# An audio tower on one core: expert choice and top-six experts with every projection in three single-pass products, routing shares through DRAM, and deeper buffers

## The chip, the cores and the metric

One of the eight cores of a Trainium2 chip runs the whole network in one launch. The metric is the device time of one execution in microseconds, the median over several executions. The engines named below are TensorE (PE, its weight loads PEld), VectorE (DVE), ScalarE (ACT), GpSimd (POOL) and SyncE (SP), which here only issues DMAs.

## The reference

The input is 16 sequences of 256 tokens, 128 channels each after the embedding: N = 4096 tokens, cut into 8 tiles of 512. Five stages follow one another, each with residual and layer norm: a convolutional stage, a two-way state-space mixer, **expert choice**, talking-heads attention, and **top-six experts**. The change touches the two in bold:

```python
# expert choice: each of 8 experts takes its 1024 strongest tokens
probs = softmax(x @ Wr)                            # (8, tokens)
chosen, w = top_k(probs_of_expert, 1024)
y[chosen] += w * (gelu(x[chosen] @ W1[e] + b1[e]) @ W2[e] + b2[e])    # 128 -> 512 -> 128
# top-six experts, 64 of width 64, and one shared expert of width 256
scores = x @ w_gate.T;  share = softmax of the 6 largest, 0 for the others
y = sum_e share[:, e] * ((silu(x @ w1[e].T) * (x @ w3[e].T)) @ w2[e])
y += (silu(x @ w_sg.T) * (x @ w_su.T)) @ w_sd.T
```

## The kernel before

Everything lies channels by tokens in SBUF: XT holds x turned, R the residual in token rows. Both stages compute all experts for all tokens and multiply by a weight that is zero where an expert doesn't take a token. Each engine has its own list of instructions, written out by hand in one function per stage, and waits on semaphores; there is no scheduler, so the text's order is the order.

**Products.** A float32 matmul goes through TensorE in two slower passes. The kernel writes some of them as three matmuls in the format fp32r instead: a value is split into a high part (a cast to fp32r) and a low part (value less high part), and high×high + high×low + low×high is summed in PSUM. "Split" below always means that pair of operations, cast and subtract.

**`expert_choice_stage`** (L1187). A *group* g = 8T + e is one expert e on one tile T. Per group, `hid` makes four blocks f of the hidden layer in PSUM (PH), three fp32r matmuls each (L1368 to L1370); ScalarE's `gelu` (L1480) writes the block to `hb`, two buffers; `out` (L1381) multiplies it by W2 in plain float32 and sums over f in PO. VectorE's `weigh` (L1567 or L1569) multiplies the result by the token weights `wb`, `add` (L1580) sums over experts. GpSimd splits W1 (L1322, L1324) and x (L1312 to L1317). The token weights come from a search on VectorE: 30 steps (`search`, L1527 to L1536), each a count of tokens over a threshold, a tiny matmul (L1397) and a select. TensorE runs two blocks of `hid` and `out` (`early`) between two steps, so groups 0 to 15 are computed while the weights are still unknown; ScalarE puts the first 24 results aside in `u` (`keep_out`). After the search the weights go to DRAM and come back broadcast over the partitions (`wb`, 2 MB a tile, L1285), and VectorE catches up on tiles 0 to 2. `turn` and `back` transpose a finished tile for residual and norm.

**`experts_stage`** (L2133). A *chunk* c is two experts of width 64, so 128 hidden rows: 32 chunks (PAIRS) and 2 for the shared expert, 34 a tile. Per chunk TensorE's `up` makes P1 = w1·x and P3 = w3·x, three fp32r matmuls each, and for the 32 pairs a tenth one, PW = pick·parts, which spreads the routing shares of the two experts over their 128 rows (L2302); `down` (L2312 to L2314) adds three matmuls into PO. ScalarE: `silu` (L2368). VectorE: `product` hx = s1·P3 (L2483) and `weigh` hf = hx·PW (L2491). ScalarE's `hidden_high` casts (L2375) and GpSimd's `hidden_low` subtracts (L2236). All of these tiles have two buffers, and `up` runs two chunks ahead of `down`:

```python
for c in range(CH):
    up(T, i, c + 2)      # or the first chunks of the next tile
    down(T, c)
    ...
```

The next tile's routing (scores, the eight largest, mask, softmax on ScalarE, weights, transpose, `gate_split`) is put between chunks 8 and 21 in pieces: `gate_top` after chunk 10, `gate_mask` after 12, `gate_weights` after 16, `gate_split` after 21. During tile 0 the expert weights stream in as 8 pieces of 3 × 272 KB; VectorE splits each (`split_piece`, L2468 and L2470), and a DMA for a piece waits until the piece before it is split.

Of the kernel before, what the change touches and what calls it, by code (L numbers as in the profile page):

```python
# [15 lines left out]
B = 16  # L16
# [1175 lines left out]
def expert_choice_stage(nc, a, R, XT, ident, w_dram):  # L1192
# [8 lines left out]
    STEPS = 2  # L1201
    with ExitStack() as ctx:
# [4 lines left out]
        xb = [m.sb(f"e_xb{i}", [P, TOK]) for i in range(2)]  # L1207
# [3 lines left out]
        w2 = m.sb("e_w2", [P, E, FC, P])  # L1211
# [5 lines left out]
        LT = m.sb("LT", [P, 2, E, B])  # L1217
        V = m.sb("V", [P, L])
        pr = m.sb("pr", [P, L])
        junk = m.sb("junk", [P, L])  # L1220
        gt = m.sb("gt", [P, L])
        eq = m.sb("eq", [P, L])
        cum = m.sb("cum", [P, L])
# [14 lines left out]
        hb = [m.sb(f"hb{i}", [P, FC, TOK]) for i in range(2)]  # L1238
        u = [m.sb(f"e_u{i}", [P, E, TOK]) for i in range(2)]
        part = [m.sb(f"part{i}", [P, TOK]) for i in range(2)]  # L1240
        acc = m.sb("acc", [P, TOK])
# [4 lines left out]
        ln = m.sb("eln", [P, SUB, P])  # L1246
# [11 lines left out]
                 "consts zero_cur off_ready w1_loaded w_high w_split x_copied x_high x_split").split()  # L1258
# [12 lines left out]
        def _(sp):  # L1271
# [7 lines left out]
            sp.dma_start(w2[:, :, :, :], a["e_w2"]).then_inc(s["w2_loaded"], 16)  # L1279
# [9 lines left out]
            load(0, 0)  # L1289
            load(1, 1)  # L1290
# [6 lines left out]
        def _(pool):  # L1297
# [9 lines left out]
            def split_x(T, i):  # L1307

                if not isinstance(T, int) or T >= 2:
                    pool.wait_ge(s["hid_done"], FC * E * (T - 1))  # L1310
                apart(pool)
                nc.gpsimd.tensor_copy(xb[i][:, :], XT[:, bass.ds(T * TOK, TOK)]).then_inc(s["x_copied"], 1)  # L1312
                pool.wait_ge(s["x_copied"], T + 1)
                apart(pool)
                nc.gpsimd.tensor_copy(xh[i][:, :], xb[i][:, :]).then_inc(s["x_high"], 1)
                pool.wait_ge(s["x_high"], T + 1)
                nc.gpsimd.tensor_tensor(xl[i][:, :], xb[i][:, :], xh[i][:, :], ALU.subtract).then_inc(s["x_split"], 1)  # L1317

# [1309 lines left out]
```

## Time and profile before

| | us |
|---|---|
| median of 3 runs | 3440.2 (3436.17 to 3471.31) |
| the profiled execution | 3457.35 |
| its span in the trace | 3455.6, mean granted clock 0.958 |
| expert choice, from its first load to its last instruction | 1707 to 2154 |
| top-six experts | 2727 to 3455.6 |
| TensorE busy over the span | 3044.5 (88%) |
| VectorE, ScalarE, GpSimd busy | 2349.1, 1711.8, 1731.2 |

An idle time in brackets behind a row names who ended it. TensorE's matmul rows overlap, so the pace is the distance between the starts of two rows and not their duration. A plain float32 matmul appears as two records.

### The profile page before, as it was taken

To read this page: it belongs to the slowest core of one execution; us is meant where nothing else is said; L and a number is where in the kernel's file an instruction comes from. 1 tells how busy PE (TensorE), PEld (TensorE's weight loads), DVE (VectorE), ACT (ScalarE), POOL (GpSimd) and SP (SyncE) were. 2 spreads that over 40 slices of the span, in tenths; PEclk is the share of its full clock that TensorE was granted. 3 is DMA by queue.
4 is the path that set the end of the run, shared out by engine and by line. 5 is a ranking of instruction groups with operands and counts; after the bars stand their busy time and mean duration, and the time that the engine had idled before them with its cause. 6 is when DMAs were issued, how large, how long until landed. Compare 5 with 4: busy or idle time off the path is not lost. (4 is left out here: it accounts for less than half of the span.)

```text
span 3455.6 us, 38314 instructions
## 1 busy us (share of the span) xinstructions
PE 3044.5 (88%) x11767; PEld 1827.3 (53%) x11767; DVE 2349.1 (68%) x4079; ACT 1711.8 (50%) x3038; POOL 1731.2 (50%) x1385
## 2 busy tenths in 40 slices
PE   8788888378989898898699998899999689999999
PEld 3334444223333343333366665677777567777777
DVE  1588888659999999999534322566565576666665
ACT  0355555155656556565145443555555335554544
POOL 0588888247776777777511000123233235555555
PEclk9899999679999999999799999899999899999999
DMA  1000000022122111211204220433334110000000
GB/s 31 0 5 10 5 10 1 4 75 74 74 74 74 66 70 74 74 72 64 75 0 99 49 49 6 158 111 135 130 115 147 41 39 4 4 4 4 4 4 7
DMA packets 69578, 176.29 MB, mean 51 GB/s; under 512 B 5673, under 2 KB 43434, under 8 KB 56706
## 3 DMA queue, kind: packets, MB, share of 16 engines
q1 hardware_dynamic: 69378, 173.84, 15.6%
q8 instruction: 100, 1.64, 0.2%
q14 instruction: 100, 0.82, 0.1%
HBM read 137.51 MB, written 36.31 MB: 50 GB/s over the span
## 5 line engine op out<-in xcount | busy, mean ns | idle before, releaser
L753 POOL TENSOR_TENSOR hc<-hs,Cs 128x1024 f32<-128x1024 f32 x256 | 603.4, 2360 | 272.6 <-DVE hs L1123 264.6
L1123 DVE TENSOR_TENSOR_SCAN hs<-dA,dbx 128x1024 f32<-128x1024 f32 x256 | 584.6, 2284 | 21.1 <-ACT dA L1047 2.0
L2236 POOL TENSOR_TENSOR x_hl<-x_hf,x_hh 128x512 fp32r<-128x512 f32 x272 | 351.5, 1293 | 355.3 <-ACT x_hh L2375 354.7
L868 PE MATMUL PY<-hc,ident 128*128 128x512 f32 x1024 | 493.2, 604 | 12.4 <-POOL hc L753 10.5
L1047 ACT ACTIVATE dA<-dl,negA 128x510 f32<-128x510 f32 x512 | 339.9, 714 | 318.6 <-DVE hs L1123 318.0
L1117 DVE TENSOR_TENSOR dbx<-du,dbx 128x1024 f32<-128x1024 f32 x256 | 309.0, 1207 | 46.0 <-PE dbx L860 45.4
L2483 DVE TENSOR_TENSOR x_hx<-x_s,xP 128x512 f32<-128x512 f32 x256 | 175.7, 686 | 216.1 <-PE xP L2296 169.3
L2368 ACT ACTIVATE x_s<-xP 128x512 f32<-128x512 f32 x272 | 162.7, 598 | 286.5 <-PE xP L2287 285.8
L868 PEld LDWEIGHTS PY<-hc,ident 128*128 128x128 f32 x1024 | 195.6, 192 | 182.1 <-issue 131.6
L1763 POOL TENSOR_TENSOR th2s<-th,ri 128x256 f32<-128x256 f32 x128 | 79.2, 619 | 383.8 <-DVE ri L2064 383.5
L1480 ACT ACTIVATE hb<-ePH,e_b 128x512 f32<-128x512 f32 x256 | 175.6, 689 | 180.3 <-PE ePH L1370 180.0
L860 PE MATMUL dbx<-rows,pick 96*128 96x512 bf16 x512 | 158.2, 391 | 93.5 <-DVE hs L1123 92.4
L1381 PE MATMUL ePO<-hb,e_w 128*128 128x512 f32 x512 | 237.4, 592 | 0.0
L1963 ACT ACTIVATE ex<-aPS,nm 128x256 f32<-128x256 f32 x256 | 119.3, 471 | 187.1 <-DVE nm L2058 187.1
L2375 ACT ACTIVATE x_hh<-x_hf 128x512 fp32r<-128x512 f32 x272 | 170.1, 625 | 54.2 <-DVE x_hf L2491 52.4
L265 PE MATMUL PO<-g,w 128*128 128x512 f32 x384 | 186.2, 623 | 2.9 <-ACT g L367 2.3
L2491 DVE TENSOR_TENSOR x_hf<-x_hx,xPW 128x512 f32<-128x512 f32 x256 | 176.0, 687 | 11.8 <-POOL x_hl L2236 3.5
L256 PE MATMUL PH<-y,w 128*128 128x512 f32 x384 | 177.3, 598 | 0.9 <-ACT y L349 0.9
L860 PEld LDWEIGHTS dbx<-rows,pick 96*128 96x128 bf16 x512 | 38.1, 99 | 257.9 <-DVE hs L1123 152.2
L367 ACT ACTIVATE g<-PH,b 128x512 f32<-128x512 f32 x192 | 118.1, 686 | 113.2 <-PE PH L256 113.2
L2069 DVE TENSOR_TENSOR al<-aPA,ah 128x512 fp32r<-128x512 f32 x128 | 87.8, 686 | 110.2 <-ACT ah L1969 109.9
L483 DVE SCALAR_TENSOR_TENSOR cv<-HP,dww,cv 128x512 f32<-128x512 f32 x192 | 154.1, 803 | 6.8
(295 smaller groups left out, 6857.0 us busy)
## 6 DMA issues: line engine op xcount, KB each, us to landing
Cs<-state_outputs SPq DMA_DIRECT2D x64, 1024.0 KB, 4.7
head_dots<-dots SPq DMA_DIRECT2D x32, 1024.0 KB, 4.4
by_head<-head_dots SPq DMA_DIRECT2D x32, 1024.0 KB, 4.8
wb<-token_weights SPq DMA_DIRECT2D x8, 2048.0 KB, 14.2
x_raw<-in_x_w SPq DMA_DIRECT2D x24, 272.0 KB, 3.0
w<-in_tok_w SPq DMA_DIRECT2D x16, 192.0 KB, 2.5
wb<-in_e_w SPq DMA_DIRECT2D x1, 2048.0 KB, 7.8
e_w<-in_e_w SPq DMA_DIRECT2D x1, 2048.0 KB, 13.0
```

The source lines that it names most:

```text
L256: mm = nc.tensor.matmul(PH[:, f, :], w1[wi][:, f * P:(f + 1) * P], y[t % 2][:, :], start=True, stop=True)
L265: mm = nc.tensor.matmul(PO[:, :], w2[wi][:, f, :], g[t % 2][:, f, :], start=(f == 0), stop=(f == FC - 1))
L753: nc.gpsimd.tensor_tensor(hc[n % NHC][:, :, :], hs[n % NHS][:, :, :], Cs[k % 2][:, n % CG:n % CG + 1, :].to_broadcast([P, CH, TOK]), ALU.m ...
L860: mm = nc.tensor.matmul(dbx[n % 2][:, c, :], pick[:, n, :], rows[d][:, :], start=True, stop=True)
L868: mm = nc.tensor.matmul(PY[c][:, :], ident[:, :], hc[n % NHC][:, c, :], start=(n == 0), stop=(n == S - 1))
L1047: ins = nc.scalar.activation(dst[:, :, lo:lo + L - 1], src[:, :, lo:lo + L - 1], ACT.Exp, scale=negA[:, d, c, n:n + 1])
L1117: nc.vector.tensor_tensor(x, du[d][:, :, :], x, ALU.mult).then_inc(s["dbx_ready"], 1)
L1123: nc.vector.tensor_tensor_scan(order(d, hs[n % NHS][:, :, :]), order(d, dA[d][n % NDA][:, :, :]), order(d, dbx[n % 2][:, :, :]), 0.0, ALU. ...
L1381: mm = nc.tensor.matmul(PO[i][:, :], w2[:, e, f, :], hb[i][:, f, :], start=(f == 0), stop=(f == FC - 1))
L2236: nc.gpsimd.tensor_tensor(hl[c % 2][:, :], hf[c % 2][:, :], hh[c % 2][:, :], ALU.subtract).then_inc(s["hidden_split"], 1)
L2483: nc.vector.tensor_tensor(dst[c % 2][:, :], s1[c % 2][:, :], P3[c % 2][:, :], ALU.mult).then_inc(s["product_done" if c < PAIRS else "hidde ...
L2491: nc.vector.tensor_tensor(hf[c % 2][:, :], hx[c % 2][:, :], PW[c % 2][:, :], ALU.mult).then_inc(s["hidden_ready"], 1)
```

## The change

**Expert choice.** W2 is split too, by GpSimd, expert by expert between its other work in tile 0 (`split_w2`); W1's splitting is spread in the same way (`split_w1(e + 2)` behind `low(e)`). The hidden block is split as well: ScalarE runs the gelu twice, into `hb` (float32) and `hh` (fp32r); the low part `hl` is made by GpSimd for blocks 0 and 1 and by VectorE for blocks 2 and 3. From group 16 on ScalarE leaves out the second gelu of block 3, and VectorE casts `hb` instead. `out` is three fp32r matmuls instead of one float32 one, and stands behind `hid` block by block. `hb`, `hh` and `hl` have one buffer where `hb` had two, with waits by block. During the search VectorE does one `low` per step, in the catch-up a pair at fixed places.

**Top-six experts.** The matmul with pick, its constants and `parts` are gone. The routing shares go to DRAM (`store_comb`) and come back broadcast over 64 partitions a half, four chunks at a time (`load_share`, 2 × 512 KB, two buffers). `weigh` now multiplies P3 in PSUM by the share, ahead of `product`. P3, `hh` and `hl` have four buffers, `s1` and `hf` three, and `up` runs three chunks ahead (AHEAD). The routing steps on VectorE are cut finer, from chunk 9 to 20, TensorE's transpose of the shares moves from chunk 18 to 23 and ScalarE's copy from 19 to 24. ScalarE makes the high parts of the expert weights; VectorE makes the high part of chunks 15 and 16.

```diff
@@ expert_choice_stage @@
-                mm = nc.tensor.matmul(PO[i][:, :], w2[:, e, f, :], hb[i][:, f, :],
-                                      start=(f == 0), stop=(f == FC - 1))
+                pe.wait_ge(s["pool_low" if f < HC else "dve_low"], HC * g + f % HC + 1)
+                apart(pe)
+                cols = slice(f * P, (f + 1) * P)
+                nc.tensor.matmul(PO[i][:, :], w2h[:, e, cols], hh[:, f, :], start=(f == 0), stop=False)
+                nc.tensor.matmul(PO[i][:, :], w2l[:, e, cols], hh[:, f, :], start=False, stop=False)
+                mm = nc.tensor.matmul(PO[i][:, :], w2h[:, e, cols], hl[:, f, :], start=False, stop=(f == FC - 1))
...
+            def low(g):
+
+                for f in range(HC):
+                    pool.wait_ge(s["gelu_done"], FC * g + f + 1)
+                    apart(pool)
+                    nc.gpsimd.tensor_tensor(hl[:, f, :], hb[:, f, :], hh[:, f, :], ALU.subtract
+                                            ).then_inc(s["pool_low"], 1)
...
+            for e in range(E):
+                low(e)
+                if e + 1 < E:
+                    split_w2(e + 1)
+                if e + 2 < E:
+                    split_w1(e + 2)
+            split_x(2, 0)
...
-                    nc.scalar.activation(hb[i][:, f, :], PH[:, f, :], ACT.Gelu, bias=b1[:, e, f:f + 1]
-                                         ).then_inc(s["gelu_done"], 1)
+                    if not isinstance(g, int) or g >= 1:
+                        act.wait_ge(s["out_read"], FC * (g - 1) + f + 1)
+                    apart(act)
+                    ins = nc.scalar.activation(hb[:, f, :], PH[:, f, :], ACT.Gelu, bias=b1[:, e, f:f + 1])
+                    if f + 1 < FC or isinstance(g, int) and g < 2 * E:
+                        ins = nc.scalar.activation(hh[:, f, :], PH[:, f, :], ACT.Gelu, bias=b1[:, e, f:f + 1])
...
+                if f + 1 == FC and not (isinstance(g, int) and g < 2 * E):
+                    nc.vector.tensor_copy(hh[:, f, :], hb[:, f, :]).then_inc(s["high_done"], 1)
+                    dve.wait_ge(s["high_done"], g - 2 * E + 1)
+                    apart(dve)
+                nc.vector.tensor_tensor(hl[:, f, :], hb[:, f, :], hh[:, f, :], ALU.subtract).then_inc(s["dve_low"], 1)
...
+                    elif T < 2 and e % 4 == 3:
+                        ahead = 2 * E + 2 + 2 * T + e // 4
+                    elif T == 2 and e in (1, 3, 7):
+                        ahead = {1: 22, 3: 23, 7: 24}[e]
+                    if ahead is not None:
+                        low(ahead, FC - 2)
+                        low(ahead, FC - 1)
@@ experts_stage @@
+                for half in range(2):
+                    src = comb_dram[i, 2 * PER * k + half:2 * PER * (k + 1):2, :].partition_broadcast(INTER)
+                    sp.dma_start(share[k % 2][half * INTER:(half + 1) * INTER, :, :], src
+                                 ).then_inc(s[f"share_loaded{k % 2}"], 16)
...
-                if c < PAIRS:
-                    mm.then_inc(s["up_half_done"], 1)
-                    pk = pick[:, 2 * c:2 * c + 2, :].rearrange("p e i -> p (e i)")
-                    after(pe, "hidden_ready", g - 1)
-                    apart(pe)
-                    mm = nc.tensor.matmul(PW[c % 2][:, :], pk, parts[i][:, :], start=True, stop=True)
...
+                nc.vector.tensor_tensor(third[:, :], third[:, :], share[c // PER % 2][:, c % PER, :], ALU.mult
+                                        ).then_inc(s["up_weighed"], 1)
```

TensorE in the expert stage, one pair chunk. Before, ten matmuls (xP is P1 and P3):

```order
L2285 MATMUL xP<-x_xh,x_w1h 128x512
L2286 MATMUL xP<-x_xh,x_w1l 128x512
L2287 MATMUL xP<-x_xl,x_w1h 128x512
L2294 MATMUL xP<-x_xh,x_w3h 128x512
L2295 MATMUL xP<-x_xh,x_w3l 128x512
L2296 MATMUL xP<-x_xl,x_w3h 128x512
L2302 MATMUL xPW<-x_parts,x_pick 128x512
L2312 MATMUL xPO<-x_hh,x_w2h 128x512
L2313 MATMUL xPO<-x_hh,x_w2l 128x512
L2314 MATMUL xPO<-x_hl,x_w2h 128x512
```

And after the change, at the same place:

```order
L2404 MATMUL xP<-x_xh,x_w1h 128x512
L2405 MATMUL xP<-x_xh,x_w1l 128x512
L2406 MATMUL xP<-x_xl,x_w1h 128x512
L2410 MATMUL xP<-x_xh,x_w3h 128x512
L2411 MATMUL xP<-x_xh,x_w3l 128x512
L2412 MATMUL xP<-x_xl,x_w3h 128x512
L2422 MATMUL xPO<-x_hh,x_w2h 128x512
L2423 MATMUL xPO<-x_hh,x_w2l 128x512
L2424 MATMUL xPO<-x_hl,x_w2h 128x512
```

The seventh matmul is gone, the other nine keep their order.

GpSimd in tile 0 of expert choice, before: it splits W1 of the experts in one run, then x for the next tile.

```order
L1322 CAST e_w1h<-wb 128x512
L1324 TENSOR_TENSOR e_w1l<-wb,e_w1h 128x512
L1312 COPY e_xb<-XT 128x512
L1315 CAST e_xh<-e_xb 128x512
L1317 TENSOR_TENSOR e_xl<-e_xb,e_xh 128x512
```

And after the change, one period of it, which stands there once per expert:

```order
L1340 TENSOR_TENSOR hl<-hb,hh 128x512 x2
L1330 CAST e_w2h<-wb 128x512
L1332 TENSOR_TENSOR e_w2l<-wb,e_w2h 128x512
L1324 CAST e_w1h<-wb 128x512
L1326 TENSOR_TENSOR e_w1l<-wb,e_w1h 128x512
```

The two low parts that TensorE waits for now stand behind the splits of two later experts' weights.

VectorE in expert choice, the catch-up on tile 0 after the change; before, the same place holds the rows of weighing and adding alone:

```order
L1624 TENSOR_TENSOR part<-e_u,wb 128x512
L1637 TENSOR_TENSOR acc<-acc,part 128x512
L1572 TENSOR_TENSOR hl<-hb,hh 128x512
L1569 CAST hh<-hb 128x512
L1572 TENSOR_TENSOR hl<-hb,hh 128x512
L1624 TENSOR_TENSOR part<-e_u,wb 128x512
L1637 TENSOR_TENSOR acc<-acc,part 128x512
```

Three instructions of group 18, on which TensorE waits, now stand between the weighings of groups 2 and 3.

## Rows read from the trace of the kernel before

**Rows 1.** windows (us; busy us and count by PE, PEld, DVE, ACT, POOL; clock; DMA; GB/s)
```profile
1734.40:1830.00 95.60, 95.60 (x342) 61.48 (x343) 30.44 (x145) 50.05 (x72) 4.10 (x5) 0.97 0.00 1
1853.30:1910.40 57.10, 57.10 (x198) 35.20 (x197) 35.23 (x71) 30.74 (x46) 6.52 (x7) 1.00 0.57 121
2742.00:2858.00 116.00, 96.00 (x365) 72.56 (x366) 84.57 (x143) 43.76 (x76) 46.78 (x36) 0.91 0.18 50
3040.00:3430.00 390.00, 372.94 (x1625) 298.33 (x1624) 244.10 (x438) 194.96 (x346) 209.26 (x164) 1.00 0.01 4
```

**Rows 2.** timeline (start us, us, engine, line), TensorE, two expert chunks and a wait
```profile
3137.53 1.00 PE L2261 MATMUL xPX<-x_wg,x_xb 128*128 128x64 f32 x8
...
3143.06 0.39 PE L2285 MATMUL xP<-x_xh,x_w1h 128*128 128x512 f32 x1
...
3145.38 0.40 PE L2285 MATMUL xP<-x_xh,x_w1h 128*128 128x512 f32 x1
...
3156.27 0.47 PE L2312 MATMUL xPO<-x_hh,x_w2h 128*128 128x512 f32 x1 [1.24 <-POOL x_hl L2236]
```

**Rows 3.** the chain that ended last, 3040 to 3240 us (start us, us, what)
```profile
3059.86 1.14 issue
...
3145.36 1.14 issue
```

**Rows 4.** tile x_ro: its copies (count: ns min/median/max, first and last start)
```profile
L2380 ACT ACTIVATE x_ro<-xPO x8: 598/600/600, 2858.2 to 3450.5; 128x512 f32<-128x512 f32 x8
```

**Rows 5.** timeline, TensorE weight loads, expert choice's out-projection
```profile
2059.38 0.19 PEld L1381 LDWEIGHTS ePO<-hb,e_w 128*128 128x128 f32 x1 [0.24 <-issue]
2059.81 0.19 PEld L1381 LDWEIGHTS ePO<-hb,e_w 128*128 128x128 f32 x1 [0.24 <-issue]
```

**Rows 6.** timeline, VectorE, first and later weighings in expert choice
```profile
1853.30 0.69 DVE L1567 TENSOR_TENSOR acc<-e_u,wb 128x512 f32<-128x512 f32 x1 [16.06 <-DMA wb<-token_weights]
...
1910.41 0.75 DVE L1569 SCALAR_TENSOR_TENSOR acc<-ePO,e_b,wb 128x512 f32<-128x512 f32 x1 [5.29 <-PE ePT L1409]
...
2055.64 0.75 DVE L1569 SCALAR_TENSOR_TENSOR acc<-ePO,e_b,wb 128x512 f32<-128x512 f32 x1 [5.26 <-PE ePT L1409]
...
2106.12 0.75 DVE L1569 SCALAR_TENSOR_TENSOR acc<-ePO,e_b,wb 128x512 f32<-128x512 f32 x1 [5.26 <-PE ePT L1409]
```

**Rows 7.** groups by line, 1707 to 1900 us
```profile
L1480 ACT ACTIVATE hb<-ePH,e_b 128x512 f32<-128x512 f32 x104 | 71.1, 689 | 46.9 <-PE ePH L1370 46.8
...
L1324 POOL TENSOR_TENSOR e_w1l<-wb,e_w1h 128x512 fp32r<-128x512 f32 x8 | 10.2, 1279 | 0.6
...
L1322 POOL CAST e_w1h<-wb 128x512 fp32r<-128x512 f32 x8 | 4.9, 612 | 7.3 <-DMA wb<-in_e_w 7.3
```

**Rows 8.** timeline, VectorE, small select beside GpSimd's weight splitting, and after it
```profile
1735.17 0.92 DVE L1527 TENSOR_TENSOR cand<-cur,bit 128x1 int32<-128x1 int32 x1
...
1738.14 0.16 DVE L1527 TENSOR_TENSOR cand<-cur,bit 128x1 int32<-128x1 int32 x1
```

**Rows 9.** timeline, VectorE, splitting expert weights with GpSimd busy, and free
```profile
2750.39 1.70 DVE L2470 TENSOR_TENSOR x_w1l<-x_raw,x_w1h 128x544 fp32r<-128x544 f32 x1
...
2752.48 0.73 DVE L2470 TENSOR_TENSOR x_w3l<-x_raw,x_w3h 128x544 fp32r<-128x544 f32 x1
```

**Rows 10.** the page, DMA issues: queue, count, KB each, median us to landing
```profile
Cs<-state_outputs SPq DMA_DIRECT2D x64, 1024.0 KB, 4.7
...
wb<-token_weights SPq DMA_DIRECT2D x8, 2048.0 KB, 14.2
```

**Rows 11.** timeline, VectorE, the first product of the expert stage
```profile
2746.57 0.68 DVE L2483 TENSOR_TENSOR x_hx<-x_s,xP 128x512 f32<-128x512 f32 x1
```

**Rows 12.** timeline, ScalarE, exp's table load inside a tile
```profile
3149.99 1.28 ACT L2356 ACT_TABLE_LOAD   x1
```

**Rows 13.** groups by line, 3040 to 3430 us
```profile
L2236 POOL TENSOR_TENSOR x_hl<-x_hf,x_hh 128x512 fp32r<-128x512 f32 x157 | 202.6, 1290 | 181.4 <-ACT x_hh L2375 181.1
...
L2483 DVE TENSOR_TENSOR x_hx<-x_s,xP 128x512 f32<-128x512 f32 x149 | 102.3, 687 | 127.7 <-PE xP L2296 101.1 <-ACT x_s L2368 26.2
```

More of the change, by code:

```diff
@@ L1201, in expert_choice_stage @@
     STEPS = 2
+    HC = FC // 2
     with ExitStack() as ctx:
@@ L1206, in expert_choice_stage @@
         w1l = m.sb("e_w1l", [P, E, F], F32R)
-        xb = [m.sb(f"e_xb{i}", [P, TOK]) for i in range(2)]
+        xb = m.sb("e_xb", [P, TOK])
         xh = [m.sb(f"e_xh{i}", [P, TOK], F32R) for i in range(2)]
@@ L1400, in _ @@
             pe.wait_ge(s["counted"], BITS + 2)
-            nc.tensor.matmul(PB[:, 0:1], before[:, :], cum[:, L - 1:L], start=True, stop=True
+            nc.tensor.matmul(PB[:, 0:1], before[:, :], part[1][:, TOK - 1:TOK], start=True, stop=True
                              ).then_inc(s["bit_sent"], 1)
@@ L1424, in unit @@
                         hid(T, g, e, ti, f)
-                    for f in range(FC):
                         out(g - 1, (e - 1) % E, (e + 1) % 2, f)
@@ L1537, in search @@
                 dve.wait_ge(s["chain"], n0 + PER * i + 3)
-            for i in range(0, BITS):
+            for i in range(BITS):
                 search(i)
@@ L1614, in _ @@
                 unit(T, T % 2, T > 0)
-            for q in range(2, TILES // 2):
+            for q in range(2, TILES // 2 - 1):
                 for i in range(2):
@@ L2152, in experts_stage @@
         w2l = m.sb("x_w2l", [P, CH * P], F32R)
-        eye2 = m.sb("eye2", [P, E])
         raw = [m.sb(f"x_raw{i}", [P, PIECE]) for i in range(3)]
-        pick = m.sb("x_pick", [P, E, INTER], F32R)
+        share = [m.sb(f"x_share{i}", [P, PER, TOK]) for i in range(2)]
         xb = [m.sb(f"x_xb{i}", [P, TOK]) for i in range(2)]
@@ L2185, in experts_stage, with by_vector, highs @@
         block = ctx.enter_context(nc.Block())
+        BY_VECTOR = (15, 16)
+        def by_vector(T, c):
+            return T + 1 < TILES and c in BY_VECTOR
+        def highs(T, c):
+            return sum(by_vector(t, k) for t in range(T) for k in range(CH)) + sum(by_vector(T, k) for k in range(c + 1))
         def after(eng, name, n):
@@ L2205, in _, with weights @@
             sp.dma_start(wg[:, :], a["x_wg"]).then_inc(s["gate_loaded"], 16)
-            sp.dma_start(eye2[:, :], a["eye2"]).then_inc(s["gate_loaded"], 16)
-            for k in range(PIECES):
+            def weights(k):
                 for n in range(3):
@@ L2544, in audio_tower @@
         attention_stage(nc, a, R, XT, ident, dots_dram)
-        experts_stage(nc, a, R, XT, ident, out)
+        comb_dram = nc.dram_tensor("expert_shares", (2, 64, TOK), F32, kind="Internal").ap()
+        experts_stage(nc, a, R, XT, ident, out, comb_dram)
 def lay_out(i):
@@ L2607, in lay_out @@
                                ).transpose(1, 0, 2).reshape(P, -1)
-    d["eye2"] = np.tile(np.eye(64, dtype=np.float32), (2, 1))
     return {k: np.ascontiguousarray(v) for k, v in d.items()}
```

404 lines of the change are left out of this document (244 added, 160 removed).

## The prediction

> **What bounds the kernel now.** I read the windows first, stage by stage, then the timeline of each stage's busiest engine, then who waits for whom. In the steady part of the expert stage TensorE is busy 372.94 of 390 us, and in expert choice all of 95.60 and all of 57.10 [rows 1]. So both stages end when TensorE ends, and only its passes and its gaps count there. The reader should see three prices. An fp32r matmul takes 0.232 us: ten of them lie between 3143.06 and 3145.38 [rows 2]. A plain float32 matmul takes two passes 0.43 us apart, so 0.86 [rows 5]. A tile of the expert stage takes 3145.36 - 3059.86 = 85.5 us [rows 3], a steady tile of expert choice 2106.12 - 2055.64 = 50.5 us [rows 6].
>
> **Expert choice, steady tiles.** Per group TensorE had 12 × 0.232 + 4 × 0.86 = 6.22 us and now has 24 × 0.232 = 5.57. Times 8, with the 0.7 us of transposes that the period leaves: 50.5 goes to 45.3. The others keep under it: ScalarE 7 gelus × 0.689 = 4.8 us a group [rows 7], GpSimd two lows × 1.28 = 2.6, VectorE two lows and an add of 0.69, a weighing of 0.75 [rows 6] and a cast of some 0.44 = 3.3. But there is a collision. VectorE's one-element select took 0.92 us beside GpSimd and 0.16 alone [rows 8]; a 128x544 subtract of two SBUF tiles took 1.70 beside it and 0.73 alone [rows 9]. The products that read PSUM kept 0.687 on average with GpSimd more than half busy [rows 1, 13]. The new lows and the add read two SBUF tiles. Each wait is about 1 us, a block's low has some 2 us to spare before TensorE asks for it, so I charge 1 us a tile: 46.3, a gain of 4.2. From 1910.41 to the end of the last tile are 4.7 periods: **-20 us** (bounds -24 with no collision, -8 where every two-input operation waits for a whole one of GpSimd's).
>
> **Expert choice, search.** Now 15 groups take 95.60 us, 6.4 each [rows 1]. After, ScalarE has 9 × 0.689 = 6.2 us a group, TensorE 5.9 with the count's matmul. But in tile 0 GpSimd has per group two lows (2.56) and two splits of 0.61 + 1.28 [rows 7], 6.3 us, and is held by VectorE's lows and selects for about 1 more. From the first gelu at 1739 its chain is 16 × 1.28 + 13 × 1.89 + 2.5 for the next x = 47.5, with 10 us of holding 57.5, so the first low of group 8 starts at 1796.5. At the old pace it could have started at 1791. Groups 9 to 15 then give back 0.2 each. I take **+4 us** for the search's end (bounds -3 if all overlaps, +10 if VectorE's step, with its low in it, sets the pace), and the weights' trip to DRAM is as before, 16 us of waiting [rows 6].
>
> **Expert choice, catch-up.** Between the first weighing, 1853.30, and the first of tile 3, 1910.41, VectorE was busy 35.23 of 57.10 us and TensorE all of it [rows 1, 6]. Now TensorE waits for VectorE's lows, and these stand behind the weighings. VectorE gets 7 × (2 × 0.69 + 0.44) = 12.7 us more, some 5 us of waits for gelus and for `turn` that it can't work around, and collisions with 14 lows of GpSimd (18 us of them, about half hit: 9). Sum 62; a few of the old waits stay too, so I take 65: **+8 us** (0 to +22). What is queued behind the new waits: the weighing of group 3 behind the low of 18, `turn` on TensorE behind the add of group 7, and so `hid` of group 20. Together expert choice comes to 4 + 8 - 20 = **-8 us**.
>
> **Expert stage, steady tiles.** The pick matmul goes 32 times a tile: 338 fp32r matmuls become 306, 78.4 us becomes 71.0. The routing's scores and two transposes take some 1.9 us more (the scores' eight passes lie in 1.00 us [rows 2]) and stay. That leaves 5.2 of the 85.5 us as waits, of the kind at 3156.27: `down` waits 1.24 us for GpSimd's low [rows 2]. The chain behind `up` is silu 0.60, two VectorE operations of 0.69, cast 0.63, low 1.29 [rows 13], 3.9 us and five handovers, some 4.6 together. Two chunks ahead gave it 2 × 10 matmuls = 4.6 us: nothing to spare. Three ahead give it 27 matmuls = 6.3. With 1.7 us to spare the finer routing steps vanish; the exp with its table load of 1.28 before [rows 12] and one back, over 3 us of ScalarE in all, still shows a little. I halve the 5.2: 71.0 + 1.9 + 2.6 = 75.5 us, a gain of 10.0 over six tiles: **-60 us** (bounds -75 and -45, where all or nothing of the rest of the waits goes and 1 us a tile is lost to late shares).
>
> **The shares' trip.** No row shows a load of this form. Rows on both sides: 1024 KB land 4.7 us after issue (Cs, four whole rows in one piece), 2048 KB of token weights, taken in single rows of 2 KB, in 14.2 [rows 10]. The new load is 2 × 512 KB in rows of 2 KB, like the second: half of 14.2 is 7.1, and with a second issue I take 8 us (bounds 5 and 14). It may start when `weigh` of the group before last ends and is needed 5 chunks × 2.09 - 0.69 = 9.7 us later. So it is hidden, except once a tile: SyncE stores the next tile's shares before it loads group 7, and ScalarE copies them after chunk 24, 4 us late; then 2 us show on VectorE, of which the 1.7 us cover most. The Trainium skill (DMA: Bandwidth & Descriptors, on measured bandwidth) asks for at least 1 MiB a DMA and promises 75% of peak for it; by it a group's megabyte would land in some 5 us and no tile would lose anything. The token weights' row speaks against it here, 2 MiB at about 150 GB/s, so the sum above goes by the row.
>
> **Expert stage, tile 0 and last.** The first product is at 2746.57 [rows 11], the tile's sum is copied at 2858.2 [rows 4]: 111.6 us. VectorE is busy 84.57 of 116.0 there and TensorE at a clock of 0.91 [rows 1]. VectorE loses 18 casts (0.44 free, up to 1.5 beside GpSimd, on average 0.65: 12 us), TensorE needs 71 + 2. I expect 84 for the tile, but 4 us later at its start, since the shares go through the queue behind the weight pieces: 2 for the store, 8 for the load, less what the weights' cast on ScalarE wins. **-24 us** (-32 to -14). The last tile took 3450.5 - 2858.2 - 6 × 85.5 = 79.3 and now needs 71 + 2: **-6 us**.
>
> **Sum.** -8 - 60 - 24 - 6 = -98 us. Against its own execution, 3457.35 us (span 3455.6), that is 3359. That execution lies 17 us over the median of the runs, and the stages' prices don't depend on it, so against 3440.2 it is **3342 us**.
>
> **The rivals.** *Collisions decide* (0.25). If each two-input operation of VectorE waits out GpSimd's, the terms of expert choice go to their upper ends short of the extremes, +8, +16 and -14, and tile 0 of the expert stage gains 14 and not 24: 10 - 50 - 14 - 6 = -60 with the steady tiles at -50, 3380 us. For it: rows 8 and 9, where the wait is the whole of the other's rest. Against: GpSimd is busy under half of a group. The Trainium skill (SBUF — State Buffer, on the shared port pair) says just that: an exclusive lock for the whole instruction, the loser fully blocked. *Nothing collides, all waits go* (0.15): -22 in expert choice, -72, -30, -7: 3309 us. For it: 4.8 against 5.57 us on ScalarE, and the spare chunk. *Slower: the shares come late* (0.05). Each half writes only 64 partitions; if it therefore takes as long as a whole megabyte, a group's load takes 14 us. The point from which it decides is 9.7. Two groups then take 14.5 for the load and 5 for four weighings at VectorE's own pace, 9.8 us a group against 9.3 now; with group 7's delay and the shared chunks a tile takes 88, 2.5 more than now: +18 over seven tiles, +5 in tile 0, and expert choice at +12 by its collisions: +35, 3475 us. Against it: both rows of DMA, which scale by bytes. *The change doesn't do what it says* (0.03), for instance waits at the wrong counts that serialise `up` and `down`: near 3440. My forecast has 0.52.
>
> **How the numbers follow.** The range holds the forecast's own terms, most of the collision case and of the free case: 3300 to 3395. A measurement of this kernel can tell about 1%, 34 us. Faster by more than that needs a time under 3406: all of the forecast, of the free case and nine tenths of the collision case, 0.90. Within 1% 0.05, slower 0.05.
>
> **What would show it.** In the profile after: nine matmuls a chunk at 2.09 us, a tile at 75 to 76; expert choice's steady tile at 46; VectorE's idle time in the catch-up near zero and TensorE waiting for hl there; the first product at about 2751 less expert choice's gain. Wrong would be: a steady tile over 80 us with VectorE waiting for a DMA, a steady tile of expert choice near 50, or a share load landing over 10 us after its issue.

## The result and the profile after

The changed kernel takes 3407.9 us (median of 15 runs) against 3443.0 us for the kernel before on the same chip, a ratio of 0.990 (95% interval 0.9865 to 0.9935). It is about 35 us faster, a third of the 98 us forecast, and outside the range of 3300 to 3395. Whole runs of one kernel scatter by some 40 us (3399.5 to 3439.1 here), in the profiles because of the first stage, which no kernel here changes (last section), so the readings below compare the lengths of stages and tiles within each profile. The profiled execution after the change has a span of 3436.6 us.

A stage starts with its first DMA. Expert choice took 2156.9 - 1707.5 = 449.4 us before and takes 2172.1 - 1718.4 = 453.7 after. The expert stage took 728.7 us and takes 3436.6 - 2742.1 = 694.5. The rows of the changed kernel that answer to [rows 4] are the copies of each tile's sum, on the timeline of ScalarE: tiles 0, 1, 2, 3, 6 and 7 of the expert stage (start and length in us, engine, line, output and input, the idle time before):

```profile
2876.71 0.60 ACT L2493 ACTIVATE x_ro<-xPO 128x512 f32<-128x512 f32 x1 [0.39 <-PE xPO L2424]
2954.81 0.60 ACT L2493 ACTIVATE x_ro<-xPO 128x512 f32<-128x512 f32 x1 [0.28 <-PE xPO L2424]
3035.74 0.60 ACT L2493 ACTIVATE x_ro<-xPO 128x512 f32<-128x512 f32 x1 [0.38 <-PE xPO L2424]
3117.41 0.60 ACT L2493 ACTIVATE x_ro<-xPO 128x512 f32<-128x512 f32 x1 [0.39 <-PE xPO L2424]
...
3359.68 0.60 ACT L2493 ACTIVATE x_ro<-xPO 128x512 f32<-128x512 f32 x1 [0.41 <-PE xPO L2424]
3431.42 0.60 ACT L2493 ACTIVATE x_ro<-xPO 128x512 f32<-128x512 f32 x1 [3.88 <-PE xPO L2424]
```

Tile 0 ends 134.6 us after the stage's start (before: 2858.2 - 2726.9 = 131.3). The six steady tiles take (3359.68 - 2876.71) / 6 = 80.5 us (before 85.5), the last one 71.7 (before 79.3). A single tile can be over 81 us and a neighbour 78; the last section says why.

Expert choice falls into stretches as in [rows 1, 6]. These are the windows of the changed kernel: the three tiles of the catch-up, the first tile of full period, and three steady ones and a part.

```profile
core 0: us, PE busy (x) PEld busy (x) DVE busy (x) ACT busy (x) POOL busy (x), PEclk, DMA share, GB/s
1863.60:1882.80 19.20, 8.93 (x30) 6.57 (x30) 16.82 (x21) 10.28 (x17) 6.43 (x4) 0.75 0.49 104
1882.80:1908.40 25.60, 21.56 (x82) 16.93 (x82) 20.05 (x35) 15.13 (x24) 10.51 (x8) 0.85 0.39 92
1908.40:1942.00 33.60, 25.61 (x106) 19.69 (x105) 26.42 (x41) 19.33 (x32) 17.87 (x13) 0.90 0.40 92
1942.00:1985.00 43.00, 42.56 (x187) 34.05 (x186) 31.67 (x53) 33.34 (x54) 24.13 (x19) 1.00 0.17 37
1985.00:2125.00 140.00, 137.22 (x598) 109.80 (x597) 89.32 (x156) 108.50 (x170) 82.13 (x61) 1.00 0.18 40
```

The steady part is as forecast: TensorE is busy all the time, and a tile takes 46.5 to 47.0 us. The catch-up is not: TensorE, busy in every one of 57.1 us before, is busy 56.1 of 78.4 us, at a granted clock that falls to 0.75, and VectorE is now busy 63.3 of 78.4 instead of 35.2 of 57.1. That still leaves VectorE idle for 15.1 us, where the prediction looked for nearly none. (From weighing to weighing the catch-up is 78.3 us; the windows above are rounded outward.)

In the expert stage the wait that remains comes once a tile. SyncE's timeline, ScalarE's and VectorE's in the tile that ends at 3117:

```profile
3089.98 0.59 ACT L2468 ACTIVATE x_cf<-xPX 64x512 f32<-64x512 f32 x1 [0.94 <-PE xPX L2389]
...
3090.64 0.48 SPq L2295 DMA_DIRECT2D expert_shares<-x_cf  x1
3091.22 14.15 SPq L2306 DMA_DIRECT2D x_share<-expert_shares  x6
...
3082.85 0.69 DVE L2601 TENSOR_TENSOR xP<-xP,x_share 128x512 f32<-128x512 f32 x1
...
3092.02 0.69 DVE L2613 TENSOR_TENSOR x_hf<-x_s,xP 128x512 f32<-128x512 f32 x1
3099.36 0.70 DVE L2601 TENSOR_TENSOR xP<-xP,x_share 128x512 f32<-128x512 f32 x1 [6.65 <-DMA x_share<-expert_shares]
```

The first row is ScalarE's copy of the next tile's shares, the second SyncE's store of them, the third the load of group 7 of this tile. The buffer for that load was free when chunk 23 had been weighed, at 3083.5, but SyncE's list has the store first, and the store waits for the copy: the load goes out at 3091.22, 7.7 us late. VectorE weighed chunk 27 at 3091.29, has nothing to do from 3092.7, and stands until 3099.36. TensorE sees half of it, and something more behind it, on its own timeline:

```profile
3099.23 0.40 PE L2411 MATMUL xP<-x_xh,x_w3l 128*128 128x512 f32 x1
3099.47 0.40 PE L2412 MATMUL xP<-x_xl,x_w3h 128*128 128x512 f32 x1
3103.02 0.77 PE L2422 MATMUL xPO<-x_hh,x_w2h 128*128 128x512 f32 x1 [3.15 <-POOL x_hl L2356]
3103.58 0.63 PE L2423 MATMUL xPO<-x_hh,x_w2l 128*128 128x512 f32 x1
3104.01 0.63 PE L2424 MATMUL xPO<-x_hl,x_w2h 128*128 128x512 f32 x1
```

Before the wait matmuls start 0.23 us apart, behind it 0.43 apart, and so until about 3109: some 14 matmuls that cost 0.2 us more each. The granted clock shows it (columns as above):

```profile
3085.00:3099.00 14.00, 14.00 (x62) 10.66 (x61) 4.86 (x8) 6.77 (x12) 7.58 (x6) 1.00 0.52 114
3103.00:3109.50 6.50, 6.48 (x16) 5.15 (x17) 2.43 (x4) 1.11 (x2) 2.50 (x2) 0.54 0.53 137
```

In this tile a wait of 3.2 us is paid for with nearly 3 us of slow matmuls; not every tile pays that (last section). The page of the profile says of the DMA (out, queue, count, KB, us to landing):

```profile
x_share<-expert_shares SPq DMA_DIRECT2D x128, 512.0 KB, 6.5
```

The two halves of group 7 took 8.1 us from the first issue to the weighing. So the load itself is what was forecast (8 us for the two halves).

In tile 0 of the expert stage VectorE and ScalarE stand in each other's way, as their timelines show at the pieces of the weights:

```profile
2780.44 0.69 DVE L2613 TENSOR_TENSOR x_hf<-x_s,xP 128x512 f32<-128x512 f32 x1
2784.82 1.38 DVE L2591 TENSOR_TENSOR x_w1l<-x_raw,x_w1h 128x544 fp32r<-128x544 f32 x1 [3.69 <-ACT x_w1h L2475]
...
2783.12 0.60 ACT L2481 ACTIVATE x_s<-xP 128x512 f32<-128x512 f32 x1 [0.97 <-PE xP L2406]
2783.61 0.62 ACT L2488 ACTIVATE x_hh<-x_hf 128x512 fp32r<-128x512 f32 x1
2784.14 0.65 ACT L2475 ACTIVATE x_w1h<-x_raw 128x544 fp32r<-128x544 f32 x1
```

VectorE has finished chunk 5 at 2781.1 and wants to subtract; ScalarE casts that piece only behind the silu of chunk 7, for which it waits for TensorE, and TensorE in turn comes to stand for hidden values that VectorE hasn't made (they reach it through GpSimd's low part). The sums of waits over the tile (engine, line, waited for: us, times, longest):

```profile
DVE x_w1l L2591 <- ACT x_w1h L2475: 27.2, 8, 5.4
PE xPO L2422 <- POOL x_hl L2356: 27.1, 8, 6.0
...
DVE xP L2601 <- DMA x_share<-expert_shares: 12.8, 2, 6.6
```

### The profile page after: what moved, and what is told of

The parts are those of the page before. It is cut to its first block and busy times, and to the rows that moved or that the text cites. A ratio compares the mean times of both kernels' runs of the same rounds, so it can differ in the third digit from the quotient of the medians.

```text
span 3436.6 us, 39608 instructions
## 1 busy us (share of the span) xinstructions
PE 2994.0 (87%) x11767; PEld 1832.7 (53%) x11767; DVE 2469.8 (72%) x4229; ACT 1829.3 (53%) x3255; POOL 1939.7 (56%) x1529
## 5 line engine op out<-in xcount | busy, mean ns | idle before, releaser
L1832 POOL TENSOR_TENSOR th2s<-th,ri 128x256 f32<-128x256 f32 x128 | 79.2, 619 | 385.6 <-DVE ri L2133 385.6
L1340 POOL TENSOR_TENSOR hl<-hb,hh 128x512 fp32r<-128x512 f32 x128 | 183.8, 1453 | 170.2 <-ACT hh L1518 169.3
L2601 DVE TENSOR_TENSOR xP<-xP,x_share 128x512 f32<-128x512 f32 x256 | 177.6, 694 | 128.4 <-PE xP L2412 75.8
L1516 ACT ACTIVATE hb<-ePH,e_b 128x512 f32<-128x512 f32 x256 | 177.1, 692 | 96.1 <-PE ePO L1421 74.5
L2613 DVE TENSOR_TENSOR x_hf<-x_s,xP 128x512 f32<-128x512 f32 x272 | 187.0, 687 | 50.0 <-PE xP L2412 28.4
L2488 ACT ACTIVATE x_hh<-x_hf 128x512 fp32r<-128x512 f32 x258 | 160.8, 624 | 50.6 <-DVE x_hf L2613 50.6
L1572 DVE TENSOR_TENSOR hl<-hb,hh 128x512 fp32r<-128x512 f32 x128 | 99.2, 776 | 99.8 <-ACT hh L1518 94.0
```

Source lines behind the costliest of these rows:

```text
L1340: nc.gpsimd.tensor_tensor(hl[:, f, :], hb[:, f, :], hh[:, f, :], ALU.subtract).then_inc(s["pool_low"], 1)
L2601: nc.vector.tensor_tensor(third[:, :], third[:, :], share[c // PER % 2][:, c % PER, :], ALU.mult).then_inc(s["up_weighed"], 1)
L2613: nc.vector.tensor_tensor(hf[g % 3][:, :], s1[g % 3][:, :], P3[(2 * i + c) % 4][:, :], ALU.mult).then_inc(s["hidden_ready"], 1)
```

## The experiments

Each is the changed kernel with the edit shown. "Stage" is the expert stage. Six profiles have this stage as the change left it (the changed kernel's and those of experiments 3 to 7): on average 687.3 us, 135.0 for tile 0 and 79.2 for a steady tile.

**1. The load of group 7 first.**

```diff
-                    if has_next and k == 6:
+                    if has_next and k == 7:
                         store_comb(T + 1, 1 - i)
```

> The changed kernel with one edit: SyncE issues the load of group 7 of the shares before the store of the next tile's shares, not behind it. Theory A (this order is what keeps a steady tile of the expert stage at 80.5 us): VectorE's wait of about 6.7 us at weighing 28 goes, the granted clock stays at full speed, a steady tile takes 75 to 77 us, the expert stage about 660 us instead of 694.5, and the run about 3373 us. Rival B (something else sets the period, the port that VectorE and GpSimd share or the routing work, and the wait only takes up slack): the wait goes but the tile stays at 79 us or more, and the run at 3400 us or more. Rival C (the lateness is only handed on): group 0 of the next tile, whose store is now later, is late by 5 us or more.

Measured: 3378.3 us, ratio 0.981 (0.9775 to 0.9851), 30 us less than the changed kernel. The copies of the sums of tiles 0 and 1 on ScalarE's timeline:

```profile
2843.71 0.60 ACT L2493 ACTIVATE x_ro<-xPO 128x512 f32<-128x512 f32 x1 [0.37 <-PE xPO L2424]
2919.38 0.60 ACT L2493 ACTIVATE x_ro<-xPO 128x512 f32<-128x512 f32 x1 [0.37 <-PE xPO L2424]
```

and the window of tile 3, columns as above:

```profile
2995.00:3070.00 75.00, 74.47 (x321) 56.56 (x320) 51.71 (x99) 41.56 (x74) 45.75 (x36) 1.00 0.51 118
```

All six steady tiles take 75.6 or 75.7 us, TensorE is busy 74.5 of 75 at full clock, and the stage takes 659.6 us. Theory A holds; B and C fall (no weighing in the stage's steady tiles waits for a DMA, so group 0 of the next tile isn't late). Tile 0, with a late group 7 of its own, ends at 128.9.

**2. Tile 0: an earlier store, and casts and subtractions spread.**

```diff
             weights(0)
-            weights(1)
             store_comb(0, 0)
+            weights(1)
...
-                    if ... T == 0 and c % 4 == 1 and c // 4 + 2 < PIECES:
-                        weights_high(c // 4 + 2)
+                    if ... T == 0 and c % 4 >= 1 and c // 4 + 2 < PIECES:
+                        weight_high(c // 4 + 2, c % 4 - 1)
...
-                    if ... T == 0 and c % 4 == 1 and c // 4 + 2 < PIECES:
-                        split_piece(c // 4 + 2)
+                    if ... T == 0 and c >= 2 and (c - 2) % 4 < 3 and (c - 2) // 4 + 2 < PIECES:
+                        split_weight((c - 2) // 4 + 2, (c - 2) % 4)
```

> The changed kernel with two edits in tile 0 of the expert stage. The store of the first tile's shares is issued before the second piece of the weights; and the casts (ScalarE) and subtractions (VectorE) of pieces 2 to 7 are spread, one to a chunk, VectorE's one chunk or more behind ScalarE's, where both were three in a row in the same chunk. Theory A (VectorE waits for casts that ScalarE reaches late, and TensorE with it): the first weighing comes about 3 us earlier after the stage's start (22.8 instead of 25.8 us), VectorE's waits for x_w1h, x_w3h, x_w2h in the tile fall from some 27 us to under 8, and tile 0 ends some 15 to 25 us after the stage's start earlier than 134.6, say at 115; the run about 3390 us. Rival B (tile 0 is slow by the sum of VectorE's own work and the collisions at the port): waits fall but the tile ends at 128 us or later.

Measured: 3380.7 us, ratio 0.982 (0.9786 to 0.9861). Tile 0 ends at 117.0 us instead of 134.6, the first weighing is at 23.7. The waits in tile 0:

```profile
DVE xP L2614 <- DMA x_share<-expert_shares: 17.2, 7, 5.3
PE xPO L2422 <- POOL x_hl L2356: 13.7, 9, 2.5
...
DVE x_w1l L2597 <- ACT x_w1h L2475: 4.6, 2, 2.4
```

Theory A holds in the main: the wait fell below 8 us and the tile lost 18, though the first weighing is 0.9 us later than expected. What is late now are the shares, which share their queue with the weights' pieces.

**3. The expert choice stage as before, the rest as changed.** The whole function of that stage is the old one.

> The expert choice stage as it was before the change, with the changed expert stage: one part of the change alone. If the changed expert choice costs a few microseconds as the two profiles say (449.4 to 453.7 us) this runs about 4 us faster than the changed kernel, 3404 us. If the difference of the two profiles in that stage is chance, it is the same within 3 us. If, against the profiles, the expert choice's change gives what was forecast (8 us), it is 3416 us.

Measured: 3400.8 us, ratio 0.989 (0.9857 to 0.9919); the fastest runs are 3394.0 here and 3399.5 for the changed kernel. In its profile the catch-up is again 57.4 us, and from the stage's start to the expert stage's are 1019.7 us, against 1023.7 with the new one. So the changed expert choice costs 4 us by the profiles, as the first case said. The medians differ by 7, but they scatter by more than that. The gain that was forecast for it falls.

**4. VectorE's low halves earlier in the catch-up.**

```diff
-                    elif T < 2 and e % 4 == 3:
-                        ahead = 2 * E + 2 + 2 * T + e // 4
-                    elif T == 2 and e in (1, 3, 7):
-                        ahead = {1: 22, 3: 23, 7: 24}[e]
+                    else:
+                        ahead = {(0, 1): 18, (0, 3): 19, (1, 0): 20, (1, 3): 21, (1, 6): 22, (2, 1): 23,
+                                 (2, 4): 24}.get((T, e))
```

> The changed kernel with VectorE's low halves of groups 18 to 24 placed earlier among the kept weighings of the expert choice stage (before weighings 1, 3, 8, 11, 14, 17, 20 instead of 3, 7, 11, 15, 17, 19, 23). Theory A (the catch-up from the first weighing to the first of tile 3, 78.3 us against 57.1 before, is long because VectorE gives TensorE its low halves late, so both wait for each other): TensorE's waits for hl and acc fall, and the catch-up takes 66 to 72 us; the run about 3398 us. Rival B (the catch-up is VectorE's own work, with each addition that meets GpSimd's work taking 1.7 instead of 0.69 us): VectorE has 63 us of work in it in any order, and the catch-up stays at 75 us or more, the run within 4 us of the changed kernel.

Measured: 3413.4 us (0.9876 to 0.9941). Neither theory foresaw it: the catch-up grows to 89.0 us. Its waits:

```profile
DVE hl L1572 <- ACT hh L1518: 21.5, 5, 7.8
...
PE ePT L1445 <- DVE acc L1637: 14.5, 2, 10.2
```

TensorE's wait for VectorE's lows did fall, from 12.0 us in the changed kernel to 3.7. But asked earlier, VectorE stands before its queue of weighings until ScalarE has the group ready, and TensorE then stands before the turn for the weighings, 14.5 us instead of 7.6. The time won in one place was lost, and more, in others.

**5. TensorE's turn of tile 0 one group later.**

```diff
-            unit(2, 0, {3: 2, 6: 1}, {6: 2})
+            unit(2, 0, {4: 2, 6: 1}, {6: 2})
```

> The changed kernel with one edit in the expert choice stage: TensorE turns the sum of tile 0 after the group of expert 4 of tile 2 instead of after that of expert 3. Theory A (TensorE stands for 7.6 us in front of this turn, because VectorE reaches the sum of tile 0 only after two low halves, and has a whole group of work that it could do meanwhile): the catch-up, 78.3 to 78.6 us, becomes 71 to 74 us. Rival B (VectorE's own work sets the catch-up, TensorE only stands elsewhere instead): 77 us or more, with a longer wait of VectorE on ePT at weighing 8 of 1.3 to 4 us.

Measured (one run, 3400.1 us): the catch-up is 77.5 us. TensorE's wait for hl grew from 12.0 to 16.2 us as the one for acc went from 7.6 to 0.3. Rival B holds, by its mark of 77 us.

**6. and 7. GpSimd's and VectorE's low halves cut to 8 columns.** The rest of these low halves is left out, so nothing but the time is of use.

```diff
+                    n = 8 if 2 * E <= g <= 3 * E else TOK
-                    nc.gpsimd.tensor_tensor(hl[:, f, :], hb[:, f, :], hh[:, f, :], ALU.subtract
+                    nc.gpsimd.tensor_tensor(hl[:, f, 0:n], hb[:, f, 0:n], hh[:, f, 0:n], ALU.subtract
...
+                n = 8 if isinstance(g, int) and 2 * E + 2 <= g <= 3 * E else TOK
-                nc.vector.tensor_tensor(hl[:, f, :], hb[:, f, :], hh[:, f, :], ALU.subtract).then_inc(s["dve_low"], 1)
+                nc.vector.tensor_tensor(hl[:, f, 0:n], hb[:, f, 0:n], hh[:, f, 0:n], ALU.subtract).then_inc(s["dve_low"], 1)
```

(The first three lines are experiment 6, the last three experiment 7.)

> The changed kernel, but GpSimd subtracts only 8 of 512 columns of its low halves for the groups 16 to 24 of the expert choice stage; the rest of these low halves is left out. Its instructions and waits stay, its time on the shared memory port goes. Theory A (collisions at the port make up about 15 of the 21 us by which the catch-up grew: VectorE's additions of 0.69 us that take 1.7 us): VectorE's additions and weighings are all at 0.69 us and the catch-up takes 60 to 66 us. Rival B (low halves placed between the weighings, and TensorE and VectorE waiting for each other, make it): 73 us or more.

> The changed kernel, but VectorE subtracts only 8 of 512 columns of its low halves for the groups 18 to 24 of the expert choice stage; the rest is left out, the casts and all waits stay. 14 subtractions of 0.61 us go from VectorE, 8.5 us. If VectorE's work sets the catch-up (rival B of the two runs before), it falls by 8 us or more, to 70 us or less; if the order of waits does, it falls by under 4 us.

Measured (one run each, 3422.5 and 3411.7 us, told by the catch-up alone): 64.6 us in experiment 6, 71.1 in 7, against 78.1 to 78.8 in the five profiles that have this part as the change left it. What GpSimd's work does to VectorE shows in the same instructions of the changed kernel and of experiment 6. First the changed kernel, VectorE (start, length) and GpSimd (two low halves in a row):

```profile
1865.22 0.69 DVE L1637 TENSOR_TENSOR acc<-acc,part 128x512 f32<-128x512 f32 x1
1865.84 0.68 DVE L1624 TENSOR_TENSOR part<-e_u,wb 128x512 f32<-128x512 f32 x1
1866.55 1.72 DVE L1637 TENSOR_TENSOR acc<-acc,part 128x512 f32<-128x512 f32 x1
...
1871.72 1.67 DVE L1637 TENSOR_TENSOR acc<-acc,part 128x512 f32<-128x512 f32 x1
1873.32 1.77 DVE L1624 TENSOR_TENSOR part<-e_u,wb 128x512 f32<-128x512 f32 x1
...
1866.44 2.97 POOL L1340 TENSOR_TENSOR hl<-hb,hh 128x512 fp32r<-128x512 f32 x2 [5.26 <-ACT hh L1518]
1871.07 3.46 POOL L1340 TENSOR_TENSOR hl<-hb,hh 128x512 fp32r<-128x512 f32 x2 [1.66 <-ACT hh L1518]
```

and the same places in experiment 6:

```profile
1868.97 0.68 DVE L1625 TENSOR_TENSOR part<-e_u,wb 128x512 f32<-128x512 f32 x1
1869.69 0.69 DVE L1638 TENSOR_TENSOR acc<-acc,part 128x512 f32<-128x512 f32 x1
...
1873.60 0.69 DVE L1625 TENSOR_TENSOR part<-e_u,wb 128x512 f32<-128x512 f32 x1
1874.32 0.69 DVE L1638 TENSOR_TENSOR acc<-acc,part 128x512 f32<-128x512 f32 x1
```

An addition or weighing that starts while GpSimd has a low half in hand takes 1.67 to 1.77 us instead of 0.69, one more microsecond each. TensorE never waits for GpSimd's low halves in this stretch of the changed kernel, so it is through VectorE that they cost. Without them VectorE is busy 52.2 of 64.6 us instead of 63.3 of 78.4: 11 us less work, and 3 us less idle time. Cutting GpSimd's work takes 78.4 - 64.6 = 13.8 us off the catch-up, cutting VectorE's own 78.4 - 71.1 = 7.3. The second is short of the 8 us that had been expected, but what was cut is smaller too: an 8-column subtraction still takes 0.3 us, so VectorE's subtractions fell from 11.6 to 5.5 us and not by 8.5. The two differences together are 21.1, near the whole growth of 21.3; no run makes both cuts, so that they simply add isn't shown. Nor is TensorE's clock kept apart: its granted share is 0.85 in the catch-up, 0.89 in experiment 6 and 1.00 before the change.

**8. Experiments 1 and 2 together.**

> The edits of the first two experiments together: the load of group 7 before the store of the shares, and in tile 0 the early store and the casts and subtractions spread. The two gained 30 and 27 us by themselves, at places of their own (steady tiles, tile 0), so together 50 to 57 us: 3351 to 3358 us, an expert stage of about 645 us with tile 0 at 117 us or less and steady tiles at 75.7. If they overlap (tile 0 had its own late group 7), the gain is 45 us or less and the run 3363 us or more.

Measured: 3366.0 us (4 runs, 3358.6 to 3388.6), ratio 0.977 (0.9694 to 0.9848), more than the 3351 to 3358 of the first case. The stage is as expected, 644.1 us, with tile 0 at 113.5 and all steady tiles at 75.6 or 75.7. But the gain is that of the second case, where the two overlap: 687.3 - 644.1 = 43.2 us, and experiment 1 alone gained 27.7 and experiment 2 alone 23.0, together 50.7. Of the 7.5 us between, 2.6 lie in tile 0, which has a late group 7 of its own (6.1 and 18.0 alone, 21.5 together). The other 5.0 are the steady tiles of experiment 2, at 78.4 instead of 79.2. Experiments 4 and 7 have such tiles too (78.5 and 78.6) without that edit, so this was no gain of it but the chance of the clock (last section).

**9. Both, with the expert choice stage as before. 10. Both, with ScalarE casting the fourth block up to group 24.** The edit of 10 (beside those of 8):

```diff
-                    if f + 1 < FC or isinstance(g, int) and g < 2 * E:
+                    if f + 1 < FC or isinstance(g, int) and g <= 3 * E:
...
-                if f + 1 == FC and not (isinstance(g, int) and g < 2 * E):
+                if f + 1 == FC and not (isinstance(g, int) and g <= 3 * E):
...
-                    dve.wait_ge(s["high_done"], g - 2 * E + 1)
+                    dve.wait_ge(s["high_done"], g - 3 * E)
```

> The expert choice stage as before the change, and the changed expert stage with both edits (load of group 7 first; early store, casts and subtractions spread in tile 0). By the stages of the profiles the old expert choice is 4 us shorter than the new one (449.4 against 453.7), by the medians of its run alone 7 us. If it adds to the two edits, this is 4 to 7 us faster than the run with both edits and the new expert choice, about 3352 to 3362 us. If the new expert choice gains in ways that the profiles of stages don't show, it is slower than that run.

> The changed kernel with both edits of the expert stage, and one in the expert choice: for the groups 16 to 24 ScalarE casts the fourth block too (as it does up to group 15), so VectorE's casts of 0.42 us, 7 of them in the catch-up, go. Theory (VectorE's work and its collisions set the catch-up, 78 us): it falls by the 7 casts with their gaps, 3 to 4 us, to 74 to 75 us, and the run is 3 to 4 us faster than with both edits alone. Rival (ScalarE's casts, 0.6 us each on the way from TensorE to the low halves, hold TensorE up as much): the catch-up stays at 77 us or more.

Measured: 3375.5 us (0.9735 to 0.9838) and 3373.8 us (0.9731 to 0.9838), 6 runs each, both from 3357 to 3390. The runs of 9 aren't 4 to 7 us faster than those of 8, as was expected, but no version of the three can be told from the others by its runs. By the profiles, expert choice to expert stage is 1019.6 us in 9 and 1023.2 in 8, so the old expert choice is again 4 us shorter. In 10 the catch-up is 77.2 instead of 78.1: the 3 to 4 us of the theory didn't come, and the rival's mark, 77 us or more, is met. VectorE's busy time fell from 63.3 to 60.5 us, so most of what it saved stands as waits.

**11. The spread alone, without the early store.**

> The changed kernel with the casts and subtractions of tile 0's weights spread, without the early store of the first shares. If the casts' order is what made tile 0 slow, tile 0 ends 118 to 121 us after the stage's start (117.0 with both, 134.6 without either), and the first weighing is at 24.5 to 26 us. If the early store did most, it ends at 128 us or later.

Measured (one run, 3423.1 us): tile 0 ends at 120.7 us and the first weighing is at 25.9. So the spread gives 14 of tile 0's 18 us (135.0 to 120.7), the early store the rest.

## Why the prediction was wrong

*Steady tiles of the expert stage, -60 forecast, -30 in the profile (-38 on average of six).* With the one late load gone, a tile takes 75.65 us against 75.5 forecast (experiment 1). That it fits so well is in part luck: the sum kept 2.6 us of waits, where TensorE in experiment 1 stands for 0.5 us a tile, and had all chunks at 2.09 us, where most go at 2.09 and 2.2 in turn. The step that failed is "ScalarE copies them after chunk 24, 4 us late; then 2 us show on VectorE, of which the 1.7 us cover most". The cause was seen, SyncE's store in front of group 7's load, but not its size: the load goes out 7.7 us late, and 6.65 us show on VectorE, 3.15 on TensorE. The load's own price, 8 us, was right. And in some tiles the granted clock fell as well, which the sum had nowhere: of the 4.8 us by which a tile of the profile exceeds 75.65, some 3 are TensorE's wait and some 2 its slower matmuls.

*Tile 0 of the expert stage, -24 forecast, +3.3 in the profile.* The sum counted the 18 casts that leave VectorE and took it that ScalarE "wins" them. The step that failed is "less what the weights' cast on ScalarE wins". The sum didn't ask where ScalarE reaches these casts: behind a silu that waits for TensorE, while VectorE stands in front of the subtraction (27.2 us) with TensorE's next operands unmade. With order alone mended the tile is 117.0 and, with group 7 in order too, 113.5, -17.8 of the -24. What is missing stays open. VectorE's waits for shares that queue behind raw pieces, 17.2 us in experiment 2, are still 8.5 in experiment 8 and may be a part of it; a version that takes the pieces off that queue was not tried.

*The last tile, -6 forecast, -7.6 measured.* Right. It has no store in front of group 7.

*Catch-up of expert choice, +8 forecast, +21 measured.* The right mechanisms at the wrong size. The sum had 35.2 + 12.7 + 9 + 8 = 65: VectorE's old work, its lows and casts, "18 us of them, about half hit: 9" for the collisions, and the waits ("some 5 us" and 3 more by rounding up). The profile has 35.2 + 15.0 + 13.1 + 15.0 = 78.3: lows and casts of eight groups fall into the stretch and not of seven, the rest of VectorE's busy time is some 13 us of collisions (cutting GpSimd's lows gave 11 of busy time and 13.8 in all, experiment 6), and VectorE is idle for 15.0. So the terms mis-sized are the waits, by 7 us, and the collisions, by 4. Before, VectorE had 22 us of idle time here, and the sum spent more than half of that reserve. Why 15 us of it weren't spent is argued and not shown by itself: turns, group order and the single set of hb, hh and hl bind VectorE, ScalarE and TensorE together. The two shifts of order that were tried (experiments 4 and 5) only moved the waits. The Trainium skill (SBUF — State Buffer, on the shared port pair) says that of a VectorE operation with two SBUF inputs and a GpSimd operation that reads SBUF, the one that starts first keeps the pair for its whole instruction and the other fully blocks. The rows of experiment 6 and of the changed kernel agree, with 1 us more for each addition that met a low half.

*Steady tiles of expert choice, -20 forecast, -16.4 measured; the search +4 forecast, -0.5 measured.* The period is 46.5 to 47.0 against 46.3, so a full tile gains 3.5 to 4.0 us where the sum had 4.2, and the first one behind the catch-up gains only 1.5 (44.3 to 42.8). The search step at GpSimd's pace doesn't show: the first weighing comes 145.3 us after the stage's start, 145.8 before.

Together: expert choice +4 where -8 was forecast, the expert stage -34 (-41 on average of six profiles) where -90 was, and -85 with its two orders mended.

None of the rivals was right. *Collisions decide* had the catch-up at +16 and is the nearest in expert choice (+10 against the +4 measured), but it had gains of 50 us in the steady tiles and 14 in tile 0 of the expert stage, where the profile has 30 and a loss of 3. *The shares come late* gave the sign that was seen, a steady tile over 80 us with VectorE waiting for a DMA, but by a load of 14 us; the load took 8, and what was late was its issue.

## What to carry to other kernels

A load that is needed at a fixed point must be issued before anything on its queue that waits for a later point; place it by the wait in front of it, not by its own length. When a step is moved from one engine to another, look up where the receiving engine comes to it, and give the consumer one chunk of distance. Work in two SBUF tiles that is shared out between VectorE and GpSimd costs VectorE more than its own share as long as VectorE is the engine that the others wait for.

## What the runs showed of the hardware

*The start of TensorE's full rate is not the same in each run.* The first stage of all these kernels is identical, yet expert choice starts at 1688.8 us in one profile and at 1725.2 in another. The windows tell it: experiment 1, then experiment 11.

```profile
40.00:60.00 20.00, 20.00 (x38) 9.32 (x38) 5.05 (x24) 1.47 (x2) 2.43 (x4) 1.00 0.00 0
60.00:80.00 20.00, 18.98 (x62) 9.32 (x61) 7.25 (x36) 4.08 (x6) 3.11 (x6) 1.00 0.00 1
```

```profile
40.00:60.00 20.00, 20.00 (x33) 9.24 (x34) 5.04 (x24) 1.47 (x2) 2.42 (x4) 1.00 0.00 0
60.00:80.00 20.00, 20.00 (x30) 8.54 (x30) 2.53 (x12) 1.47 (x2) 1.21 (x2) 1.00 0.00 1
...
100.00:120.00 20.00, 20.00 (x30) 8.54 (x29) 2.52 (x12) 1.47 (x2) 1.21 (x2) 1.00 0.00 0
```

TensorE is busy nearly all the time in both, but between 60 and 80 us it does 62 matmuls in the one and 30 in the other, which still does 30 after 100 us. The granted clock reads 1.00 in all these rows, but that is for want of a record: the trace's first clock record, at the upper level, stands at 55.8 us in experiment 1 and at 156.6 in experiment 11. Over the 13 profiles the start of expert choice goes with it: a first record at 55 to 56 us and a start at 1688.8 to 1690.2 (six profiles), at 98 and 1707.5 to 1711.0 (three, the kernel before among them), at 112 and 1718.4 (the changed kernel), at 156 and 1721.4 to 1725.2 (three). So the rise to the upper of the two levels (2.4 GHz, behind 1.2) comes at another time from execution to execution, and that is worth up to 36 us, the size of the change. What brings it about stays open: in experiment 11 TensorE was busy throughout the rows shown and still did not have it. It also sets the profiles of experiments 8 and 9 apart: the one of 9 is 18 us longer (3377.1 against 3359.4), but its expert choice starts 21 us later, and all that follows is 3 us shorter. For executions without a profile the same cause is likely, and not shown.

*A wait of 3 us costs 3 or 6.* In the changed kernel's profile TensorE waits once in each steady tile of the expert stage, for 2.4 to 3.6 us. Where the wait was 2.4 us (tile 1), the granted clock stayed at 1.00 and the tile took 78.1 us. In the other five it went to its lower level, 0.5, for about 3 us (tiles of 80.0 to 80.9 us) or about 7 (81.7 and 81.8), and matmuls started 0.43 us apart instead of 0.23. But the wait's length doesn't decide it alone: in the six profiles with this order 25 of 36 steady tiles kept the full clock, with waits of up to 3.2 us, and took 78.1 to 78.9 us. In experiments 1, 8, 9 and 10, whose longest wait in a steady tile is 0.5 us, and in the kernel before, with 1.5 us, the clock stays at 1.00 and tiles of one profile agree within 0.15 us.
